# Four graphs per loop turn, joined score products and one pair product in a four-layer graph kernel

## The diff under test

Four turns are written out in the body of each engine's loop, with targets that count four graphs per loop turn. The loop goes from 59 turns of one to 14 turns of four (turns 8 to 63 of the list); eight turns ahead of it and five behind it are straight code. Semaphore targets stay a multiple of the loop's register plus a constant.

Score steps of two stages that are next to each other in the list, and whose heads lie on different rows of TensorE, are issued with their products alternating; the waits of both come first. Stage D takes its heads in the order 2, 3, 0, 1, 6, 7, 4, 5. In the new list there is one such place: C's first score step (heads 0 and 1) and A's last (heads 6 and 7, which lie on rows 64 to 127).

In step "pairs" of stage C, one product gives both sides (two float32 products of 128x256 instead of four); each side is then taken out of the same bank, first by ACT and then by DVE, with a factor per row that is 0 or 1.

The order of the list and the starting steps of B, C and D are new (24, 30, 22 become 23, 28, 16).

```diff
-FIRST_STEP = {"A": 0, "B": 24, "C": 30, "D": 22}
-TURNS = ("AABCADDCDABCADBADCDDDCDCDADBADBBADCBABCDADCBACADCADABDDADAABBCABDAABDDCADADBBCDAADDDCCDBBADCACADCADA"
-         "ADACAAACDCCADCBCDACBADAAAAABABBCACADCDAACAACCCDABACABDCBCCCDADDDADDDDCBCDCCABDCDDC")
+FIRST_STEP = {"A": 0, "B": 23, "C": 28, "D": 16}
+UNROLLED = 4
+TURNS = ("ADDABDAADDDACBCDACBCDDABADDBDDDBDACDBACDDAADBACCACDACADDBDCAACBDDCDDBDDADCBADCAADDAABACCCDDCADBBACAC"
+         "ADADADCBADBABCDAACCDAABBCABCADCCCADBAACCDAAAADCABCBCBDACABACCCDBACDAADDCDBCCCDAADA")
...
         def nth(s, name, at, k):
-            i, lag = at
-            return i * PER_GRAPH[s][name] + (k - (lag + 1) * PER_GRAPH[s][name])
+            (loop, place), lag = at
+            per = PER_GRAPH[s][name]
+            return loop * (UNROLLED * per) + (k + (place - lag - 1) * per)
...
-            with pe.Fori(LOOP.start, LOOP.stop) as i:
-                go(i)
+            with pe.Fori(LOOP.start, LOOP.stop) as loop:
+                for place in range(UNROLLED):
+                    go((loop, place))
...
+            def apart(s1, p1, s2, p2):
+                rows_of = [{h % GROUP for h in HEADS_IN_ORDER[s][2 * p:2 * p + 2]} for s, p in ((s1, p1), (s2, p2))]
+                return s1 != s2 and not rows_of[0] & rows_of[1]
...
                         for t in range(NT):
-                            for r in range(2):
+                            for s, at, p in with_next:
+                                for h in HEADS_IN_ORDER[s][2 * p:2 * p + 2]:
...
-                        for side in range(2):
-                            for k in range(KT):
-                                m = mm(b[side][:, 0, :], wlr_s[:, k, side].rearrange("p h d -> p (h d)"), hT["C"][:, k, :], k == 0, k == KT - 1)
+                        for k in range(KT):
+                            m = mm(b[0][:, 0, :], wlr_s[:, k].rearrange("p h d -> p (h d)"), hT["C"][:, k, :], k == 0, k == KT - 1)
                         m.then_inc(sem("C", "lr_psum"), 1)
...
-                        nc.scalar.activation(lr[:, 0, :], b[0][:, 0, :], ACT.Identity, bias=unit[:, 0:1]).then_inc(sem("C", "lr_ready"), 1)
+                        nc.scalar.activation(lr[:, 0, :], b[0][:, 0, :], ACT.Identity, bias=unit[:, 0:1], scale=unit[:, 1:2]).then_inc(sem("C", "lr_ready"), 1)
...
-                        V.tensor_scalar(lr[:, 1, :], b[1][:, 0, :], unit[:, 1:2], None, ALU.add).then_inc(sem("C", "lr_ready"), 1)
                         V.tensor_scalar(beyond_flag[:], b[1][:, 1, N - 1:N], EVEN + 1.0, None, ALU.is_gt).then_inc(sem("C", "beyond_flag"), 1)
+                        dve.wait_ge(sem("C", "lr_ready"), nth("C", "lr_ready", at, 1))
+                        V.tensor_scalar(lr[:, 1, :], b[0][:, 0, :], unit[:, 2:3], unit[:, 1:2], ALU.mult, ALU.add).then_inc(sem("C", "lr_ready"), 1)
```

More of the change, by code:

```diff
@@ L43, with eight @@
 LN_NO = {("A", "pre"): 0, ("B", "post1"): 0, ("B", "post2"): 1, ("B", "pre"): 2, ("C", "pre"): 0, ("D", "pre"): 0}
[L45 to L49, removed]
+HEADS_IN_ORDER = {"A": (0, 1, 2, 3, 4, 5, 6, 7), "C": (0, 1, 2, 3), "D": (2, 3, 0, 1, 6, 7, 4, 5)}
+NO = {s: {h: k for k, h in enumerate(HEADS_IN_ORDER[s])} for s in "ACD"}
+def eight(s):
+    h = HEADS_IN_ORDER[s]
+    return (("scores", 0), ("top", h[0]), ("top", h[1]), ("exp", h[0]), ("exp", h[1]), ("scores", 1), ("top", h[2]), ("top", h[3]),
+            ("turn", h[0]), ("move", h[0]), ("exp", h[2]), ("turn", h[1]), ("move", h[1]), ("exp", h[3]), ("scores", 2), ("top", h[4]), ("top", h[5]),
+            ("turn", h[2]), ("move", h[2]), ("exp", h[4]), ("turn", h[3]), ("move", h[3]), ("exp", h[5]),
+            ("recip", 0), ("weigh", 0), ("spread", 0), ("normal", 0),
+            ("scores", 3), ("top", h[6]), ("top", h[7]), ("turn", h[4]), ("move", h[4]), ("exp", h[6]), ("turn", h[5]), ("move", h[5]), ("exp", h[7]),
+            ("turn", h[6]), ("move", h[6]), ("turn", h[7]), ("move", h[7]), ("recip", 1), ("weigh", 1), ("spread", 1), ("normal", 1))
 FOUR = (("scores", 0), ("more", 0), ("slope", 0), ("top", 0), ("slope", 1), ("exp", 0), ("top", 1), ("exp", 1),
@@ L55 @@
     "A": (("prepare",), ("stats", "pre"), ("scale", "pre"), ("adj_turn",), ("masks",), ("norm", "pre"), ("relu", "pre"),
-          ("v",), ("q",), ("k",), *EIGHT, ("attn_out",), ("attn_add",)),
+          ("v",), ("q",), ("k",), *eight("A"), ("attn_out",), ("attn_add",)),
     "B": (("prepare",), ("stats", "post1"), ("scale", "post1"), ("norm", "post1"), ("relu", "post1"),
@@ L63 @@
     "D": (("prepare",), ("stats", "pre"), ("scale", "pre"), ("norm", "pre"), ("relu", "pre"), ("v",), ("q",), ("k",),
-          *EIGHT, ("attn_out",), ("attn_add",)),
+          *eight("D"), ("attn_out",), ("attn_add",)),
 }
 LAG = {"A": 0, "B": 2, "C": 3, "D": 4}
-FIRST_STEP = {"A": 0, "B": 24, "C": 30, "D": 22}
-TURNS = ("AABCADDCDABCADBADCDDDCDCDADBADBBADCBABCDADCBACADCADABDDADAABBCABDAABDDCADADBBCDAADDDCCDBBADCACADCADA"
-         "ADACAAACDCCADCBCDACBADAAAAABABBCACADCDAACAACCCDABACABDCBCCCDADDDADDDDCBCDCCABDCDDC")
+FIRST_STEP = {"A": 0, "B": 23, "C": 28, "D": 16}
+UNROLLED = 4
+TURNS = ("ADDABDAADDDACBCDACBCDDABADDBDDDBDACDBACDDAADBACCACDACADDBDCAACBDDCDDBDDADCBADCAADDAABACCCDDCADBBACAC"
+         "ADADADCBADBABCDAACCDAABBCABCADCCCADBAACCDAAAADCABCBCBDACABACCCDBACDAADDCDBCCCDAADA")
 LN = {"ln_stats": 2, "ln_aggr": 2, "ln_var": 1, "ln_rstd": 1, "ln_z": 2, "zT_psum": 1, "hT_ready": 1}
@@ L110, in build @@
         ablk_s = sb("ablk_s", [P, KT, EC])
-        wlr_s = sb("wlr_s", [P, KT, 2, H2, HD])
-        unit = sb("unit", [P, 2])
+        wlr_s = sb("wlr_s", [P, KT, H2, HD])
+        unit = sb("unit", [P, 3])
         rows_s = sb("rows_s", [P, len(ROWS), D])
@@ L182, in nth, with graph @@
         def nth(s, name, at, k):
-            i, lag = at
-            return i * PER_GRAPH[s][name] + (k - (lag + 1) * PER_GRAPH[s][name])
+            (loop, place), lag = at
+            per = PER_GRAPH[s][name]
+            return loop * (UNROLLED * per) + (k + (place - lag - 1) * per)
         def past(s, name, at):
             return nth(s, name, at, 0)
+        def graph(at):
+            (loop, place), lag = at
+            return loop * UNROLLED + (place - lag - 1)
         def later(at):
-            return not (isinstance(at[0], int) and at[0] - at[1] <= 1)
+            return not (isinstance(at[0][0], int) and graph(at) < 1)
         def flat(pair):
@@ L206, in build, with known, steps_at @@
         LAGS = [step[1] for step in ROUND]
[L207 to L211, removed]
+        first = -(-(max(LAGS) + 2) // UNROLLED)
+        last = (graphs + min(LAGS) + 1) // UNROLLED
+        LOOP = range(first, last)
+        OPENING = [(0, i) for i in range(min(LAGS), first * UNROLLED)]
+        CLOSING = [(0, i) for i in range(last * UNROLLED, graphs + max(LAGS) + 1)]
+        def known(turn):
+            return isinstance(turn[0], int)
+        def steps_at(turn):
             for s, lag, what, *arg in ROUND:
-                if not isinstance(i, int) or 1 <= i - lag <= graphs:
-                    yield s, (i, lag), what, arg
+                if not known(turn) or 0 <= graph((turn, lag)) < graphs:
+                    yield s, (turn, lag), what, arg
         block = ctx.enter_context(nc.Block())
@@ L247, in load, with go @@
                         sp.sem_inc(wait_carried, 1)
-                sp.dma_start(adji[s][:], adj_v[i - (lag + 1)]).then_inc(sem(s, "adj_loaded"), 16)
+                sp.dma_start(adji[s][:], adj_v[graph(at)]).then_inc(sem(s, "adj_loaded"), 16)
                 if s in "AB":
-                    sp.dma_start(xin[s][:], x_v[i - (lag + 1)]).then_inc(sem(s, "x_loaded"), 16)
+                    sp.dma_start(xin[s][:], x_v[graph(at)]).then_inc(sem(s, "x_loaded"), 16)
             def store(at):
-                i, lag = at
                 sp.wait_ge(sem("D", "out_ready"), nth("D", "out_ready", at, 1))
                 sp.sem_inc(wait_carried, 1)
-                sp.dma_start(out_v[i - (lag + 1)], xo[:]).then_inc(sem("D", "out_stored"), 16)
-            def go(i):
+                sp.dma_start(out_v[graph(at)], xo[:]).then_inc(sem("D", "out_stored"), 16)
+            def go(turn):
                 for s in "ABCD":
[L260 to L266, removed]
-                go(i)
[L268 to L271, removed]
+                    if not known(turn) or 0 <= graph((turn, LAG[s] - 1)) < graphs:
+                        load(s, (turn, LAG[s] - 1))
+                if not known(turn) or 0 <= graph((turn, LAG["D"])) < graphs:
+                    store((turn, LAG["D"]))
+            until = (graphs + min(LAG.values()) - 1) // UNROLLED
+            for i in range(min(LAGS) - 1, LOOP.start * UNROLLED):
+                go((0, i))
+            with sp.Fori(LOOP.start, until) as loop:
+                for place in range(UNROLLED):
+                    go((loop, place))
+            for i in range(until * UNROLLED, graphs + max(LAGS) + 1):
+                go((0, i))
             sp.wait_ge(sem("D", "out_stored"), 16 * graphs)
```

(129 more changed lines are left out.)

## The program it belongs to

```python
h = relu(layernorm(x)); x = x + L0(h, adj)   # 8-head masked attention, feed-forward of 1024
h = relu(layernorm(x)); x = x + L1(h, adj)   # mean over neighbours
h = relu(layernorm(x)); x = x + L2(h, adj)   # 4 heads, edge types:
#   weight = sum_t (adj == t) * (e_src[h,t,i] + e_dst[h,t,j]); leaky relu, softmax, weigh, layernorm
h = relu(layernorm(x)); x = x + L3(h, adj)   # 8-head masked attention
```

## The kernel as it stood

| | before |
|---|---|
| median of three runs | 4747.41 us (4745.05 to 4749.88) |
| the profiled execution: its own time, and its span | 4747.14 us, 4745.4 us |
| granted TensorE clock, mean of the span | 0.981 |
| PE busy | 4445.9 us (94%) |
| PEld busy | 3463.7 us (73%) |
| DVE busy | 3093.7 us (65%) |
| ACT busy | 2862.3 us (60%) |
| POOL busy | 1029.5 us (22%) |
| chain that ended last | PE 77%, issue 11%, DVE 8% |
| one turn: 2021.80 to 2093.60 us | 71.80 us, of which PE busy 68.67 |

### Profiler output for the unedited kernel

How to read it: one execution, slowest core, us unless ns; L and a number is a source line. 1 busy time by engine, 2 the same in 40 slices (tenths; PEclk the granted TensorE clock), 3 DMA queues, 4 the chain that set the end, 5 groups by cost and what they waited for, 6 DMA issues and landing times.

```text
span 4745.4 us, 106985 instructions
## 1 busy us (share of the span) xinstructions
PE 4445.9 (94%) x29320; PEld 3463.7 (73%) x29320; DVE 3093.7 (65%) x12996; ACT 2862.3 (60%) x8453; POOL 1029.5 (22%) x974
## 2 busy tenths in 40 slices
PE   6999999999999999999999999999999999999997
PEld 4777777777777777777777777777777777777764
DVE  3576666666666666666666666666666666666653
ACT  2466566566566566566566566666666665665653
POOL 1222222221221221221221221222222222222210
PEclk8999999999999999999999999999999999999996
DMA  2000000000100000100100000010010000000000
GB/s 75 26 30 31 19 30 23 27 30 19 32 29 19 32 29 19 32 30 18 32 30 18 31 31 18 29 32 18 29 32 18 30 30 20 30 23 27 25 19 10
DMA packets 126095, 128.18 MB, mean 27 GB/s; under 512 B 7744, under 2 KB 124480, under 8 KB 125504
## 3 DMA queue, kind: packets, MB, share of 16 engines
q1 hardware_dynamic: 125632, 124.20, 8.2%
HBM read 107.40 MB, written 16.78 MB: 26 GB/s over the span
## 4 chain that ended last, share of the span: by engine, by line
PE 77%; issue 11%; DVE 8%; ACT 1%; DVEq 1%; POOL 1%; DMA 0%; SPq 0%; POOLq 0%; ACTq 0%
PE bank_B L456 24%; PE bank_D L456 15%; PE bank_A L456 14%; PE bank_C L456 9%; PE bank_D L538 5%; PE bank_A L538 5%; DVE pr_D L753 2%; POOL rstd_A L298 1%; DVE pr_C L809 1%; PE bank_D L553 1%; PE bank_B L486 1%; PE bank_C L538 1%; DVE z_D L714 1%; PE bank_C L486 1%; PE bank_C L663 1%
## 5 line engine op out<-in xcount | busy, mean ns | idle before, releaser
L412 ACT ACTIVATE pr_A<-pr_A,nmax_A 128x256 f32<-128x256 f32 x1024 | 512.1, 508 | 56.9 <-DVE nmax_A L753 56.7
L753 DVE CUSTOM_DVE_ANT_0 pr_D<-bank_D,mask_D 128x256 f32<-128x256 f32 x1024 | 382.7, 421 | 232.0 <-PE bank_D L456 230.5
L412 ACT ACTIVATE pr_D<-pr_D,nmax_D 128x256 f32<-128x256 f32 x1024 | 507.1, 502 | 2.3 <-DVE nmax_D L753 2.3
L417 ACT ACTIVATE pT_D<-bank_D 128x512 f32<-128x512 f32 x512 | 303.4, 593 | 295.1 <-PE bank_D L538 294.7
L456 PE MATMUL bank_B<-hT_B,w_s 128*128 128x256 f32 x2048 | 476.4, 381 | 0.3 <-ACT hT_B L388 0.2
L456 PE MATMUL bank_B<-w_s,ffT 128*128 128x256 f32 x2048 | 474.0, 379 | 0.0
L538 PE MATMUL bank_D<-ident,pr_D 128*128 128x128 f32 x2048 | 328.5, 285 | 134.0 <-DVE nmax_D L753 128.1
L456 PEld LDWEIGHTS bank_B<-w_s,ffT 128*128 128x128 f32 x2048 | 379.1, 190 | 47.2 <-issue 1.0
L753 DVE CUSTOM_DVE_ANT_0 pr_A<-bank_A,mask_A 128x256 f32<-128x256 f32 x1024 | 381.3, 420 | 46.0 <-PE bank_A L456 40.9
L456 PEld LDWEIGHTS bank_B<-hT_B,w_s 128*128 128x128 f32 x2048 | 375.9, 191 | 45.9 <-ACT hT_B L388 1.3
L538 PEld LDWEIGHTS bank_D<-ident,pr_D 128*128 128x128 f32 x2048 | 245.0, 145 | 212.0 <-DVE nmax_D L753 152.2
(11 more groups left out here) (166 smaller groups left out, 10169.1 us busy)
## 6 DMA issues: line engine op xcount, KB each, us to landing
adji_A<-adj SPq DMA_DIRECT2D x64, 256.0 KB, 2.7
xin_A<-x SPq DMA_DIRECT2D x64, 256.0 KB, 2.8
adji_B<-adj SPq DMA_DIRECT2D x64, 256.0 KB, 3.2
xin_B<-x SPq DMA_DIRECT2D x64, 256.0 KB, 3.4
adji_C<-adj SPq DMA_DIRECT2D x64, 256.0 KB, 3.9
adji_D<-adj SPq DMA_DIRECT2D x64, 256.0 KB, 4.0
out<-xo SPq DMA_DIRECT2D x64, 256.0 KB, 2.2
w_s<-w SPq DMA_DIRECT2D x2, 1024.0 KB, 9.0
```

The source lines that it names most:

```text
L412: nc.scalar.activation(pr[s][:, h % GROUP, t, :], pr[s][:, h % GROUP, t, :], ACT.Exp, scale=-1.0, bias=nmax[s][:, h, t:t + 1], accum_out=r ...
L417: nc.scalar.activation(pT[s][:, h % GROUP], b[h % 2][:], ACT.Copy).then_inc(sem(s, "pT_ready"), 1)
L753: V.tensor_tensor_reduce(pr[s][:, h % GROUP, t, :], b[h % 2][:, t, :], mask[s][:, t, :], -1.0, HUGE, ALU.add, ALU.min, nmax[s][:, h, t:t + ...
```

## On the chip

Run time went down by 5.4%.

The changed kernel takes 4486.98 us (median of 4 runs, 4482.13 to 4497.94), the kernel before 4747.84 us in the same session. The ratio is 0.9458, with a 95% interval of 0.9443 to 0.9473: 257 us less. The prediction was 4593 us with a range down to 4530 us, so the direction was right and the gain was much too small.

A forecast was written before the change was run, and what follows sets the result against it. The prediction took TensorE, busy 94% of the span, as the bound. Gains of 85, 63 and 26 us sum to 174 us, giving 4573 us; 20 us given back makes 4593 us, range 4530 to 4665 us.

The forecast's parts named there:

- the order 20 us as a cost: New order of steps: moves every other wait, and part of what the jump hid may return; 20 us given back.
- three priced terms: Gains claimed for fewer loop jumps, 85 us, one pair product, 63 us, and joined score steps, 26 us: 174 us.
- the jumps: Loop jumps: VectorE's stall delays layer 3's softmax step, TensorE waits about 1.9 us each; 45 fewer save 85 us.
- the pair product: Pair sums in stage C: half of a group keeping TensorE busy for 126.3 us goes, saving 63 us.
- the joined scores: Alternating two score steps, one place per graph: half of a possible 0.8 us saved, 0.4 x 64 = 26 us.
- TensorE bounds the kernel: Whole kernel: TensorE is busy 94% of the span, idle only about 3.1 us of a 71.8 us turn.
- The wait of layer 2's mask product, 49.0 us, stays: TensorE's wait in stage C, 49.0 us: comes once per graph behind the edge branch, not the jump, and stays.
- A slower kernel through the order, by 3 us more of waits per turn: TensorE's softmax waits: 64 turns cost 192 us, about 4765 us; chance of slower by over 0.2% was 0.04.

## Afterwards

### Why the prediction was right about the sign and wrong about the size

**What made the kernel faster is the new order of the steps.** The kernel before with the new list of steps, starting steps and order of D's heads, and nothing else, took 4547.8 us, ratio 0.9553 (0.9537 to 0.9569). That is 212 of the 257 us. These three edits were not tried one by one. Conversely, with the old order put back in the changed kernel it took 4693.24 us, 206 us more than the 4486.98 us of the change. The prediction charged the order 20 us as a cost and gave it no gain; that step failed. Its three priced terms, 174 us for the jumps, the pair product and the joined scores, measured 15 us, 27 us and at most 7 us when each was undone beside the new order. So most of the gain came through the part that was booked as a cost, and that much of the right direction was luck. Some of it was not: with the old order the other edits still gave a ratio of 0.9883.

**How the order does it.** The loop's jump stops VectorE for 2.3 to 2.4 us. In the old list its next work holds two softmax steps of layer 3, at places 6 and 8 of 182 (counted from 0), and transposes at places 13 and 19 need what VectorE makes there. TensorE waited 128.1 us for it in all, of which 21.1 us stayed when only the loop was unrolled. In the new list the first such step behind the jump is at place 20, and the transposes at places 1 and 8 use what was made ahead of the jump. With the new order alone VectorE still stands 139.7 us at 58 jumps (137.9 us before), but TensorE's wait is 19.7 us. Likewise the branch on VectorE that layer 2's mask product needs stood 3 places ahead of that product and stands 6 places ahead now: that wait went from 49.0 to 1.4 us, and layer 2's transposes from 23.3 to 1.6 us. These sum to about 178 us; smaller new waits, such as 35.7 us for layer 0's normalised rows, take some back, and the idle time falls by 137 us.

**The other part of the order's gain is busy time.** With the same number of records it is 60 us less with the new order alone. From the starts of TensorE's records between 1000 and 4000 us of the span, waits taken off, the score products cost about 0.3 us less per turn and the softmax transposes about 0.4 us less. The score products' share is a net of gains and a loss: layer 2's first scores and layer 0's last ran one after the other in the kernel before (2.06 us for both), the second released 1.00 us late, and run side by side now (1.09 us). Layer 2's second scores and layer 3's first ran side by side before (1.09 us) and follow one another now (1.93 us), since layer 3's new order of heads puts them on the same rows. Layer 3's last scores and layer 0's next overlap a little more (1.55 us, now 1.38 us). Why the transposes take less was not settled by a run.

**TensorE bounds the kernel: right.** It went from 94% to 97% busy.

**45 fewer jumps are worth 85 us: right for the old order, not beside the new one.** Unrolling alone took 4644.1 us, 104 us less than before. Undoing it in the changed kernel cost 15 us (4501.87 us): there VectorE's stall reaches TensorE only as a wait of 33.1 us for layer 0's normalised rows, and the unrolled loop, which takes that wait away, makes TensorE itself stand for 15.1 us at its 13 jumps. The prediction saw the stall and the wait and took the first as the wait's only remedy. More work between the stall and its consumer is another remedy, and the two remedies do not add.

**"The wait of layer 2's mask product, 49.0 us, stays": wrong.** It went with the order, from 49.0 to 1.4 us.

**One pair product is worth 63 us: too much.** With the two products back the kernel took 4530.01 us, ratio 0.9515 against 0.9458, so it is worth 27 us by the ratios, some 10 us either way; TensorE's busy time differs by 52.9 us in the profiled executions. The term took half of the busy time of the product's group, 126.3 us, as time saved; the group fell by 55.3 us, to 71.0 us, and the time by less. Why not all of TensorE's saving shows in the time is open.

**Alternating the products of two score steps is worth 26 us: wrong mechanism.** Without it the kernel took 4493.83 us, ratio 0.9465 (0.9450 to 0.9481) against 0.9458: nothing measurable. TensorE runs two neighbouring score steps side by side anyway when they use different rows; in that run layer 0's first product started 0.03 us after layer 2's first although all eight records of layer 2's step stand ahead of it in the program. So the alternation adds nothing that can be measured, and the 1.13 us per step, read from a step that stood alone, was the wrong price. By the Trainium skill's page "TensorE: Matmul & The Clock Gate", section "The mechanism", products at different row positions overlap, and this trace agrees. The same section has products start strictly in program order; this trace does not, for a later product started ahead of earlier ones that wait for the same rows, and the measurement decides.

**A slower kernel through the order, by 3 us more of waits per turn: it did not happen.** TensorE's idle time fell by 137 us with the new order alone. That parts can fit badly was seen elsewhere: with the old order and all other edits the time was 4693.24 us, 49 us worse than with the unrolling alone.

### What to carry to other kernels

A stall on an engine that is not the bottleneck can be removed or hidden, and the two gains did not add here: before pricing its removal, ask whether the same change also moves its consumer away. In a software pipeline whose bottleneck engine still idles a few per cent, a new order of steps is an edit with a gain of its own, bounded by that engine's idle time (here 299.5 us, of which the order took 137) and by how its neighbouring steps overlap. Put a neighbour on other rows and let TensorE overlap the two; interleaving them by hand bought nothing measurable here, while two neighbours that came to lie on the same rows followed one another and took 0.84 us more per turn.

### What the runs showed of the hardware that was not expected

- A product on idle rows starts ahead of earlier products in the program that wait for their own rows: 0.03 us after the first of eight records that stand ahead of it.
- At a loop's jump VectorE stood 2.4 us on average in the kernel before (137.9 us in 58 times) and 2.5 us in the four-turn loop (32.7 us in 13). TensorE and ScalarE have no such wait in the kernels with one graph per loop turn; in the four-turn loop of the changed kernel they stood 15.1 and 24.9 us at its 13 jumps. The instruction queues moved more there too: 273 packets of queue q8 against 22. That the one causes the other was not tested.
- Behind the branch of layer 2 VectorE stood as long as at a jump or longer: 177.0 us in 63 times in the kernel before (2.8 us each), 209.1 us in 61 in the changed one (3.4 us each).
- In the changed kernel with the old order, TensorE's granted clock went to 0.53 for one product behind a stretch with 7.28 us busy of 8.90 us. Apart from the span's two ends it was at its lower level for 51 us in all, while the unrolled old kernel, with 4 records more per graph, had none there.
